# A scan and an FFN in one kernel: late moments ahead of GpSimd's DMAs, three chunks in plain fp32, projection in 32-row tiles, last batch stored by ScalarE

**Profiler page.** One profiled execution on the slowest core, in us unless ns is written; L12 is line 12 of the kernel. 1 busy time (PEld: TensorE's weight loads), 2 busy tenths in 40 slices (PEclk: granted clock), 3 DMA queues, 4 the chain that ended last, 5 costly groups with the idle time before them and its releaser, 6 DMA issues.

```text
span 93.4 us, 1720 instructions
## 1 busy us (share of the span) xinstructions
PE 81.3 (87%) x608; PEld 66.9 (72%) x608; DVE 76.0 (81%) x240; ACT 40.8 (44%) x69; POOL 19.4 (21%) x36
## 2 busy tenths in 40 slices
PE   3993599998795999999999999999999999999400
PEld 3991245766693699857865788999999879998200
DVE  0579999900599999999999999999999888997800
ACT  4033704699177889989796856402000000000000
POOL 4000501029305994252733000000000000000000
PEclk9999655899999999999999999999999999999997
DMA  0999950027600799999996600000000025002785
GB/s 19 299 279 295 276 38 32 29 59 138 118 2 0 132 188 182 181 192 167 155 160 115 112 0 7 4 0 0 0 7 0 0 61 164 0 0 62 212 242 165
DMA packets 13048, 9.55 MB, mean 102 GB/s; under 512 B 1136, under 2 KB 10864, under 8 KB 13040
## 3 DMA queue, kind: packets, MB, share of 16 engines
q0 software_dynamic: 2304, 4.20, 26.6%
q1 hardware_dynamic: 10464, 5.12, 21.5%
q10 hardware_dynamic: 272, 0.13, 0.5%
HBM read 3.15 MB, written 2.10 MB: 56 GB/s over the span
## 4 chain that ended last, share of the span: by engine, by line
PE 59%; DMA 12%; SPq 7%; DVE 5%; POOL 4%; issue 3%; ACT 2%; DVEq 1%; POOLq 0%
PE psO L437 13%; DMA b_sb<-in_L_ffn_b_dram 12%; PE psM L437 8%; PE psT L437 8%; PE psM L398 6%; PE psF L413 6%; PE psF L417 5%; PE psF L414 5%; SPq L168 5%; PE psO L451 4%; POOL x_sb L204 2%; PE psM L451 2%; PE psT L451 2%; ACT g_sb L311 1%; PE psT L375 1%
## 5 line engine op out<-in xcount | busy, mean ns | idle before, releaser
L311 ACT ACTIVATE g_sb<-psF,b_sb 128x512 f32<-128x512 f32 x30 | 20.3, 691 | 7.2 <-PE psF L417 7.2
L437 PEld LDWEIGHTS psO<-w_sb,g_sb 128*128 128x128 f32 x128 | 15.4, 192 | 0.8 <-DVE x_sb L731 0.3
L437 PE MATMUL psO<-w_sb,g_sb 128*128 128x128 f32 x128 | 15.7, 276 | 0.0
L413 PE MATMUL psF<-xT_hi,w_hi 128*128 128x512 f32 x30 | 13.8, 460 | 0.4 <-ACT g_sb L311 0.2
L414 PE MATMUL psF<-xT_hi,w_lo 128*128 128x512 f32 x30 | 12.1, 403 | 0.0
L417 PE MATMUL psF<-xT_lo,w_hi 128*128 128x512 f32 x30 | 12.0, 402 | 0.0
L398 PE MATMUL psM<-xT,wmT 128*32 128x256 f32 x128 | 9.4, 445 | 2.2 <-ACT xT L288 1.2
L204 POOL DMA_DIRECT2D x_sb<-b_sb x8 | 9.4, 1208 | 6.2 <-DMA b_sb<-in_L_ffn_b_dram 5.9
L208 POOL DMA_DIRECT2D x_sb<-xn x8 | 8.3, 1058 | 9.1 <-DMA x_sb<-b_sb 9.1
L540 DVE BATCH_NORM_STATS2 stats<-x_sb 128x6 f32<-128x128 f32 x32 | 6.9, 283 | 3.5 <-DMA x_sb<-in_L_attn_x_dram 3.5
L398 PEld LDWEIGHTS psM<-xT,wmT 128*32 128x32 f32 x128 | 4.4, 124 | 6.0 <-issue 3.0
(11 more groups left out here) (79 smaller groups left out, 127.5 us busy)
## 6 DMA issues: line engine op xcount, KB each, us to landing
x_sb<-b_sb POOLq DMA_DIRECT2D x8, 256.0 KB, 5.3
x_sb<-xn POOLq DMA_DIRECT2D x8, 256.0 KB, 4.9
out_dram<-x_sb SPq DMA_DIRECT2D x16, 128.0 KB, 2.0
x_sb<-in_L_attn_x_dram SPq DMA_DIRECT2D x7, 256.0 KB, 4.9
w_sb<-in_L_ffn_w_dram SPq DMA_DIRECT2D x2, 256.0 KB, 4.6
b_sb<-in_L_ffn_b_dram SPq DMA_DIRECT2D x1, 256.0 KB, 11.6
x_sb<-in_L_attn_x_dram ACTq DMA_DIRECT2D x1, 128.0 KB, 3.0
x_sb<-in_L_attn_x_dram SPq DMA_DIRECT2D x1, 128.0 KB, 2.7
```

The source lines that it names most:

```text
L311: nc.scalar.activation(g_sb[:, c, j], f_bank(j, c), ACT.Gelu, bias=b1_sb[:, c:c + 1]).then_inc(gelu_ready, 1)
L413: nc.tensor.matmul(bank, w1_hi[:, cols], xT_hi[:, j % NX], start=True, stop=False)
L437: nc.tensor.matmul(o_cols(j, g // 2)[:, (g % 2) * D:(g % 2 + 1) * D], g_sb[:, c, j, g * P:(g + 1) * P], w2_sb[:, c], start=first, stop=Fal ...
```

**Timings so far.**

| what | us |
|---|---|
| time, median of 3 runs | 95.34 (95.24 to 95.46) |
| the profiled execution: its time | 95.14 |
| its span | 93.4 |
| TensorE busy | 81.3 (87%) |
| VectorE busy | 76.0 (81%) |
| ScalarE busy | 40.8 (44%) |
| GpSimd busy | 19.4 (21%) |

**Task.**

```python
# x: (16, 256, 128), fp32 throughout
xn  = layernorm(x)
z   = rms_norm(xn)
M   = (z @ W_m.T).reshape(16, 256, 32, 2, 2)
M   = M / maximum(sqrt(sum(M**2 over the 2x2)), 1e-6)
S[t] = M[t] @ M[t-1] @ ... @ M[0]          # 2x2 products, per sequence and head
h   = (S @ v_vec).reshape(16, 256, 64)
attn = xn + out_scale * (h @ W_proj.T)
ffn  = gelu(xn @ w1 + b1) @ w2 + b2        # 128 -> 512 -> 128
out  = x + attn + ffn
```

**Change tried.** GpSimd computes the variances of the last four chunks before its first two b2 DMAs, not after. Chunks 0, 1 and 2 go through the first layer as one fp32 product a block, from `xT` and `w1_sb`, with no rounded part and no low part; xn of chunk 5 is made by ScalarE and no longer by VectorE. W_proj is kept once per 32 rows, not in a block-diagonal form with zeros; two batches are projected in one call, in four row tiles of 32, and in a second turn the tiles change batches. For the last batch TensorE adds `x + b2 + xn` into the banks by a product with the identity, and ScalarE copies the banks out and stores them. TensorE's first products are interleaved differently, with two more warm-up products and three behind the first transposes. The orders of work on ScalarE, TensorE and VectorE are changed in many places; the parts that matter here are shown.

```diff
-WARM_UP = 12
+WARM_UP, BRIDGE = 14, 3
...
-        wp_bd = sb("wp_bd", [P, 2, 2, D])
+        wp_sb = sb("wp_sb", [P, 2, D])
...
-        DVE_XN, ACT_XN = (0, 1, 2, 3, 4, 5), (6, 7)
+        PLAIN = (0, 1, 2)
+        DVE_XN, ACT_XN = (0, 1, 2, 3, 4), (5, 6, 7)
...
+        def split_no(j):
+            return sum(i not in PLAIN for i in range(j + 1))
+        def slot(j):
+            return (split_no(j) - 1) % NX
+        def slot_free(eng, j):
+            if split_no(j) > NX:
+                before = next(i for i in range(NJ) if i not in PLAIN and split_no(i) == split_no(j) - NX)
+                eng.wait_ge(f1_done, HC * (before + 1))
...
+        def store(eng, b, r):
+            gs = slice(2 * r, 2 * r + 2)
+            for half in range(NT):
+                eng.dma_start(out_v[b, half][:, gs], x_sb[:, NT * b + half, gs]).then_inc(out_stored, 16)
...
-            for b in range(NB):
+                sp.dma_start(wp_sb[g * K:(g + 1) * K], W_proj).then_inc(wp_loaded, 16)
+            for b in range(NB - 1):
                 for r in range(2):
-                    gs = slice(2 * r, 2 * r + 2)
                     sp.wait_ge(y_ready, 2 * b + r + 1)
-                    for half in range(NT):
-                        sp.dma_start(out_v[b, half][:, gs], x_sb[:, NT * b + half, gs]).then_inc(out_stored, 16)
+                    store(sp, b, r)
...
             mean_squares(1, mv[:, 2:4, :, 1])
+            late_moments()
+            mean_squares(2, late_var[:, :, :])
             add_b2(0)
             add_b2(1)
-            late_moments()
-            mean_squares(2, late_var[:, :, :])
             add_b2(2)
             add_xn(0)
...
+            def output(b, r):
+                act.wait_ge(y_done[b][r], 1)
+                nc.scalar.copy(x_sb[:, NT * b:NT * (b + 1), 2 * r:2 * r + 2].rearrange("p h g d -> p h (g d)"),
+                               O_BANKS[b][:, r].rearrange("p (h n) -> p h n", h=NT)).then_inc(y_last, 1)
+                act.wait_ge(y_last, r + 1)
+                store(act, b, r)
...
             std_dev(0)
+            std_dev(1)
             round_w1()
-            std_dev(1)
+            take_xT(0)
+            take_xT(1)
             floors(0)
-            hi_part(0)
-            take_xT(0)
-            hi_part(1)
-            take_xT(1)
             std_dev(2)
             squares(0)
             gelus(0)
...
             squares(3)
             gelus(6)
             gelus(7)
+            output(3, 0)
+            output(3, 1)
...
             def ffn_in(j, blocks=range(HC)):
-                if j == 0:
+                if j in PLAIN:
+                    pe.wait_ge(w1_loaded, 16)
+                    pe.wait_ge(xT_ready, j + 1)
+                else:
                     pe.wait_ge(w1_ready, 1)
-                pe.wait_ge(hi_ready, j + 1)
+                    pe.wait_ge(hi_ready, split_no(j))
                 for c in blocks:
                     if j == 1 and c < 2:
                         pe.wait_ge(gelu_ready, c + 1)
                     elif j > 0:
                         pe.wait_ge(gelu_ready, HC * j + c - 1)
                     bank, cols = f_bank(j, c), slice(c * P, (c + 1) * P)
-                    nc.tensor.matmul(bank, w1_hi[:, cols], xT_hi[:, j % NX], start=True, stop=False)
-                    nc.tensor.matmul(bank, w1_lo[:, cols], xT_hi[:, j % NX], start=False, stop=False)
+                    if j in PLAIN:
+                        half = j % NT
+                        nc.tensor.matmul(bank, w1_sb[:, cols], xT[:, j // NT % 2, :, half * P:(half + 1) * P],
+                                         start=True, stop=True).then_inc(f1_done, 1)
+                        continue
+                    nc.tensor.matmul(bank, w1_hi[:, cols], xT_hi[:, slot(j)], start=True, stop=False)
+                    nc.tensor.matmul(bank, w1_lo[:, cols], xT_hi[:, slot(j)], start=False, stop=False)
                     if c == 0:
-                        pe.wait_ge(lo_ready, j + 1)
-                    nc.tensor.matmul(bank, w1_hi[:, cols], xT_lo[:, j % NX], start=False, stop=True).then_inc(f1_done, 1)
+                        pe.wait_ge(lo_ready, split_no(j))
+                    nc.tensor.matmul(bank, w1_hi[:, cols], xT_lo[:, slot(j)], start=False, stop=True).then_inc(f1_done, 1)
...
-            def project(b):
-
-                q, bq = b // BQ, b % BQ
-                if b == 0:
-                    pe.wait_ge(bd_ready, 1)
-                pe.wait_ge(h_ready, (BQ + 1) * q + bq + 2)
-                for half in range(NT):
-                    for i in range(2):
-                        for r in range(2):
-                            rows = slice(64 * r, 64 * (r + 1))
-                            mm = nc.tensor.matmul(o_cols(NT * b + half, r),
-                                                  h[rows, q, i, bq * T + half * P + 1:bq * T + (half + 1) * P + 1],
-                                                  wp_bd[rows, i].rearrange("p g e -> p (g e)"),
-                                                  start=False, stop=i == 1, skip_group_check=True)
-                            if half == NT - 1 and i == 1:
-                                mm.then_inc(y_done, 1)
+            def add_residual(b):
+                for j in range(NT * b, NT * (b + 1)):
+                    pe.wait_ge(xn_added[j], 16)
+                for r in range(2):
+                    nc.tensor.matmul(O_BANKS[b][:, r].rearrange("p (h g d) -> p h g d", h=NT, g=2), ident[:, :],
+                                     x_sb[:, NT * b:NT * (b + 1), 2 * r:2 * r + 2], start=False, stop=False,
+                                     skip_group_check=True)
+            def project(q):
+                if q == 0:
+                    pe.wait_ge(wp_ready, 1)
+                pe.wait_ge(h_ready, (BQ + 1) * (q + 1))
+                for turn in range(2):
+                    if turn == 1:
+                        pe.wait_ge(turned, G * (q + 1))
+                    for half in range(NT):
+                        for i in range(2):
+                            for g in range(G):
+                                bq = (g + turn) % 2
+                                b, rows, start = q * BQ + bq, slice(g * K, (g + 1) * K), bq * T + half * P + 1
+                                mm = nc.tensor.matmul(o_cols(NT * b + half, g // 2)[:, (g % 2) * D:(g % 2 + 1) * D],
+                                                      h[rows, q, i, start:start + P], wp_sb[rows, i],
+                                                      start=False, stop=i == 1, skip_group_check=True)
+                                if half == NT - 1 and i == 1:
+                                    mm.then_inc(y_done[b][g // 2] if turn == 1 else turned, 1)
             pe.wait_ge(ident_ready, 1)
-            for _ in range(WARM_UP):
-                nc.tensor.matmul(psF[:, 0, 0:P], ident[:, :], ident[:, :], start=True, stop=True)
+            def keep_clock(n):
+                for _ in range(n):
+                    nc.tensor.matmul(psF[:, 0, 0:P], ident[:, :], ident[:, :], start=True, stop=True)
+            keep_clock(WARM_UP)
             transpose_x(0)
...
+            keep_clock(BRIDGE)
+            ffn_in(0, (0,))
             transpose_x(1)
+            ffn_in(0, (1,))
             matrices(0)
+            ffn_in(0, (2, 3))
             transpose_floors(0)
-            ffn_in(0)
             ffn_in(1, (0, 1))
+            ffn_out(0, (0,))
+            ffn_in(1, (2,))
             transpose_x(2)
-            ffn_in(1, (2, 3))
-            ffn_out(0, (0,))
+            ffn_in(1, (3,))
             transpose_x(3)
...
+            ffn_out(5, (0, 1, 2))
+            project(0)
             ffn_in(7, (2,))
-            ffn_out(2, (2, 3))
-            ffn_out(3, (0,))
+            ffn_out(5, (3,))
             ffn_in(7, (3,))
-            ffn_out(3, (1, 2, 3))
-            ffn_out(4)
-            ffn_out(5)
-            project(0)
+            ffn_out(6)
+            ffn_out(7, (0,))
+            add_residual(3)
+            ffn_out(7, (1, 2, 3))
             project(1)
-            ffn_out(6)
-            ffn_out(7)
-            project(2)
-            project(3)
...
-                dve.wait_ge(y_done, 2 * b + r + 1)
+                dve.wait_ge(y_done[b][r], 1)
...
-                wp = wp_bd[:, :, :, :].rearrange("p i g e -> p (i g) e")
-                nc.vector.tensor_tensor(wp, wp, osc_sb[:, :].unsqueeze(1).broadcast_to([P, 4, D]),
-                                        ALU.mult).then_inc(bd_ready, 1)
+                nc.vector.tensor_tensor(wp_sb[:, :, :], wp_sb[:, :, :], osc_sb[:, :].unsqueeze(1).broadcast_to([P, 2, D]),
+                                        ALU.mult).then_inc(wp_ready, 1)
...
             step(scans[1], 9)
             output(0, 0)
             output(0, 1)
-            step(scans[1], 20)
+            step(scans[1], 24)
             output(1, 0)
-            step(scans[1])
             output(1, 1)
             output(2, 0)
             output(2, 1)
```

(223 more changed lines are left out.)

**Outcome.** The edit saved 5.3% of the run time.

The changed kernel took 90.11 us (median of 4 runs, 89.83 to 90.76) where the kernel before took 95.29 us (95.16 to 95.46): a ratio of 0.947, 95% interval 0.941 to 0.952. It is 5.2 us faster; 2.9 us were forecast. The profiled execution took 90.28 us; its span went from 93.4 to 88.5 us.

A forecast was written before the change was run, and what follows sets the result against it. The prediction took TensorE to bound the kernel: -4.5 us early waste, +1.3 us work and -0.3 us tail gave -3.5 us; 0.6 us of new small waits made it -2.9 us, so 92.4 us, range 91.0 to 94.6 us.

The forecast's parts named there:

- TensorE bounds the kernel: TensorE sets the time, nearly gapless from 30 us to the end of the last projection at 87.5 us.
- the early waste: Between 10 and 20 us: plain first-layer products started early and moments put first win 4.5 us of TensorE time.
- new small waits: Waits for GELU pace and for the outputs of batch 0 before bank psO is reused: 0.6 us more.
- The work itself: TensorE's products: twelve plain blocks add 2.3 us, the last batch's residual 1.8, projections save 2.8; net 1.3 us more.
- the way to 102 us: Projections: if the 32-row tiles do not overlap at all, 64 products take 14 us, not 4.6; about 102 us in total.
- The tail behind the last projection: From the last projection to the end, 5.9 us before: two queues share the stores, 0.3 us less.

**Why the prediction was wrong.**

**The main cause of the measured outcome.** The 5.2 us come from two things that pay in full only together: GpSimd computes the late moments ahead of its first b2 DMAs, and TensorE has work in every early gap, so that its granted clock does not fall to half. In the kernel before, the moments first gave 2.0 us alone, twelve identity products in the gaps, which compute nothing, gave 1.0 us alone, and both gave 5.3 us: 89.86 us, as fast as the whole change. The moments were late because the b2 DMAs, ahead of them in GpSimd's order, wait for the load of b2, which lands at 19.80 us (chain of waits of the kernel before):

```profile
8.17 11.63 DMA b_sb<-in_L_ffn_b_dram
...
24.09 0.27 POOL late_sum L234
```

In the changed kernel they are ready at 18.3 us and not at 24.4. With the moments alone, TensorE still ran from 10 to 17 us at 0.51 of full clock. That is 3.4 us of full-speed work lost (7 us x 0.49, an estimate), and the products, added to the moments, brought 3.3 us (93.14 to 89.86). With the products alone, TensorE ran dry at 22 us, waiting behind VectorE's wait of 5.3 us for the moments. A gap can cost twice: once while TensorE stands, and again where it works at half clock behind it. Behind the late moments the first part shows in the time of every execution and the second does not: where the mean clock stayed at 0.992 or above, the kernel before with the products alone took 93.94 to 94.04 us and the changed kernel with the moments late again 93.66 us, 4.1 and 3.6 us more than the same kernels with the moments first. Their slowest executions, at 0.954 and 0.946, took 96.37 and 97.57 us.

**That TensorE bounds the kernel, and that the time is 92.4 us with a range down to 91.0.** The first held, in both kernels: the end of the last projection moved from 87.52 to 82.26 us, and the tail behind it hardly changed. The second failed: 90.11 us is below the range.

**The step that failed: 4.5 us for the early waste.** The prediction put what TensorE gains early, from plain products that are ready sooner and from the moments put first, at 4.5 us. The mechanism was right and the term too small; that either cause alone would bring little was not foreseen, and not needed for the sum. The term was read from 10 to 20 us alone, where 5.9 us of full-speed work had come out of ten. But TensorE also lost 1.8 us by idling from 20 to 30 us, and 0.7 us from 8 to 10 us (windows of the kernel before; the first busy time is TensorE's):

```profile
20.00:25.00 5.00, 4.28 (x26) 3.31 (x24) 0.62 (x4) 3.61 (x7) 3.72 (x10) 1.00 0.74 134
25.00:30.00 5.00, 3.95 (x30) 3.31 (x33) 5.00 (x18) 3.40 (x7) 0.99 (x3) 1.00 0.02 2
```

What it measured can be counted by TensorE's order of work. At 29.9 us the kernel before had done the transposes of four chunks and of two batches' floors, one product with W_m, ten first-layer blocks and three second-layer blocks, 13.8 us of work at its prices from 30 us on (0.44, 0.22, 1.9, 0.70 and 0.89 us each). At 29.8 us the changed kernel had done six, two, two, twelve and three of them, 18.0 us at the same prices. That is 4.2 us ahead, and it had paid 2.0 us more for its plain blocks: 6.2 us were won, not 4.5.

**0.6 us of new small waits, for the pace of GELU and for the outputs of batch 0.** This term failed too: they did not appear where they were looked for. In the changed kernel TensorE waits 1.1 us for the first GELU, in the early stretch counted above, and 0.2 us twice between the two turns of a projection, which is part of the projection's measured time. Nothing else is new. The outputs of batch 0 were out in time.

**The work itself: plain blocks and the residual product cost more, the projections less, together 1.3 us more.** It came out at 1.2. Twelve plain blocks cost 12 x (0.87 - 0.70) = 2.0 us where 2.3 were forecast, the residual product 1.72 where 1.8 were. The projections cost 2 x 2.44 = 4.9 us, where 4.6 were forecast and 7.4 had been paid, so 2.5 us less. Thirty-two products of 128 columns one after another would be 7.1 us, an estimate at the 0.22 us of a product over all 128 rows; they took 2.44, so the four row tiles run 2.9 times as fast, and the way to 102 us, in which they do not overlap, is excluded. The Trainium skill, "TensorE: Matmul & The Clock Gate", Part 3, gives 3.07 times for four row tiles of 32 with 512 columns; the 2.9 here, with 128 columns and a wait of 0.2 us in the turn, are near it.

**The tail behind the last projection, 0.3 us less with two engines storing.** Wrong in sign: it grew by nearly 0.4 us (93.4 - 87.52 = 5.9, 88.5 - 82.26 = 6.2). ScalarE copies 0.59 us, issues for 0.98 us, copies 0.59 us again and issues for 1.13 us, one after another, and the last store leaves no sooner. With the old end put back the kernel took 89.28 us against 90.11: the new end, with the residual product it needs, gave nothing, and probably cost 0.8 us.

The sum in measured terms: -6.2 (early) + 1.2 (work) + 0.4 (tail) = -4.6 us, against -4.9 in the spans of the two profiled executions (93.4 and 88.5 us) and -5.2 in the medians. What is left is not attributed. Of the 2.3 us between forecast and result, the early term makes 1.7, the missing waits 0.6 and the work 0.1, while the tail takes 0.7 back.

**What the other parts are for.** Put back alone in the changed kernel, the split form of the first three chunks took 92.81 us and the late moments behind the DMAs 96.36 us. So the plain chunks earn their 2.0 us as work that is ready at 8 us: without them TensorE waits 3.1 us for the low part of w1, and in some executions its clock falls as well. The row tiles were not put back alone; their 2.5 us are read from the rows of the projections. Why the changed kernel, with 1.2 us more real work than before, is level with the kernel that only has the moments first and the twelve products, was not separated: its better early order must make up for it. This last is argued, not shown.

**What to carry to other kernels.**

Look in the windows for what TensorE's clock does behind a gap, since the gap can cost a second time there, and look at the mean clock of every execution, not only of the profiled one; a few products that compute nothing can be worth more than the time they take. When an engine's order holds back a small result that another engine waits for, move it ahead of what has to wait for a transfer. Before adding up single changes, ask which gap appears once the first is closed: here two fixes of 2.0 and 1.0 us were worth 5.3 us together.

**What was not expected of the hardware.**

The clock fell in the kernel before although TensorE never stood still for longer than 1.2 us between 7 and 12 us. Its windows of one microsecond (TensorE's busy time, then clock, DMA share and GB/s):

```profile
7.00:8.00 1.00, 0.13 (x2) 1.00 1.21 302
8.00:9.00 1.00, 0.58 (x2) 1.00 1.22 290
9.00:10.00 1.00, 0.76 (x3) 1.00 1.23 291
10.00:11.00 1.00, 0.44 (x2) 0.55 1.22 290
11.00:12.00 1.00, 0.40 (x4) 0.50 0.83 208
```

It was thinly busy, 0.4 to 0.8 of each microsecond from 8 us on, and from about 10 us at 1.2 and not 2.4 GHz. In the changed kernel a gap of 1.1 us at 15 us, with dense work on both sides, left the clock at 1.00. "TensorE: Matmul & The Clock Gate" of the Trainium skill, Part 1, says that the throttled state is the default one and that activity releases it. The lengths of the products agree: in the changed kernel those of the warm-up lasted 0.42 us a record before 5 us, and the identity products behind the first transposes 0.27 us (the profile gives a clock of 1.00 for both stretches, which does not fit the first). In the kernel before, a row of small gaps was enough to bring the half clock back; with twelve products in them the clock stayed at 1.00 from 10 to 17 us.

In nineteen executions of the kernel before on one chip the mean clock was 0.944 to 0.967, so it probably fell early in each of them. The fall behind the late moments is not the same in every execution: the changed kernel with the moments put back took 93.66 us once, at a mean clock of 0.992, and 95.5 to 97.6 us in the nine others, at 0.943 to 0.975.
